# A graph layer with counts as matrix products: six banks counted among the products in front, tables of 26 or 24 pairs, words widened on ScalarE, and the layer norm in two parts

## The diff under test

The first six banks of a chunk, not four, are counted between the products of the chunk before, and the half sums are placed behind later banks. The tables cover 26, 24, 26, 24 and 26 pairs (the last with one of padding) where each of the five covered 25 and one of padding. Two of the casts of the keys go to ScalarE, the test that every word is covered becomes Abs and Sign on ScalarE, and the copy of the turned keys comes after bank 20. The place table has one buffer for two. In the last stage the scales of the first 32 tiles are made ahead of the last four blocks; ScalarE normalises these 32, VectorE the other 17.

```diff
-BLOCKS_B = BP // INTER
+EDGES_OF = (0, 26, 50, 76, 100, 126)
+LAST_BANK = (6, 10, 16, 20, 25)
-AHEAD = 4
-AHEAD_AT = (26, 31, 36, 41)
-HALVES_AT = (5, 9, 13, 17, 21)
-SUMS_AT = ({10: 0, 18: 1}, {6: 2, 14: 3})
-TURNS_AT = ({15: 0, 23: 1}, {11: 2, 19: 3})
+AHEAD = 6
+AHEAD_AT = (22, 27, 32, 37, 42, 47)
+HALVES_AT = (8, 12, 16, 20, 24)
+SUMS_AT = ({13: 0, 21: 1}, {9: 2, 17: 3})
+TURNS_AT = ({16: 0, 24: 1}, {12: 2, 20: 3})
+KEYS_COPY_AT = 20
+COVER_AT = 4
-ACT_TILES = 2
+FRONT = 8
+ROOT_AT = 20
 ...
+            def widen_words(c):                      # ScalarE
+                act.wait_ge(words_split, c * 3 + 3)
+                nc.scalar.copy(lo_f[0:PAIRS, :], lo_i[0:PAIRS, :]).then_inc(words_wide, 1)
+                nc.scalar.activation(node_f[0:PAIRS, :], node_i[0:PAIRS, :], ACT.Identity, scale=float(NT),
+                                     bias=pair_key[0:PAIRS, bass.ds(c, 1)]).then_inc(words_wide, 1)
+            def count_cover(c):
+                act.wait_ge(keys_made, c + 1)
+                nc.scalar.activation(off_middle[0:PAIRS, :], node_f[0:PAIRS, :], ACT.Abs, bias=middle[0:PAIRS, 0:1]
+                                     ).then_inc(keys_measured, 1)
+                act.wait_ge(keys_measured, c + 1)
+                nc.scalar.activation(off_middle[0:PAIRS, :], off_middle[0:PAIRS, :], ACT.Sign, scale=-1.0,
+                                     bias=middle[0:PAIRS, 1:2], accum_out=covered[0:PAIRS, bass.ds(c, 1)]
+                                     ).then_inc(cover_counted, 1)
 ...
                     copy_chunk(p * 2 + odd, odd, p * PER_PAIR + LEAD, SUMS_AT[odd])
-                    copy_keys(p * 2 + (odd + 1))
                     if odd:
                         copy_sums(p * PER_PAIR + (LEAD + PER_PAIR - 1), 0)
+                    widen_words(p * 2 + (odd + 2))
                     for k in range(AHEAD):
+                        if k == COVER_AT:
+                            count_cover(p * 2 + (odd + 2))
                         copy_bank(p * 2 + (odd + 1), k, 1 - odd)
 ...
             def even(c, p, last=False):              # VectorE
                 first = p * PER_PAIR + LEAD
-                put(first, 0, after=True)
-                put(first + 1, 1)
+                put(first)
                 mark_pair(p, 3)
-                mark_batch(c, 3)
+                mark_batch(c, 4)
                 if not last:
                     mark_pair(p, 4)
-                mark_batch(c, 4)
+                    split_words(c + 2)
                 add(first, 0, base_of(first), c + 1)
+                put(first + 1)
                 if not last:
-                    make_keys(c + 2)
                     mark_pair(p, 5)
                     mark_pair(p, 6)
-                    put(first + 2, 0)
                     mark_batch(c + 1, 0)
+                    join_keys(c + 2)
                     stage_row(c + 3)
                     stage_tile(c + 4)
                     mark_batch(c + 1, 1)
                     add(first + 1, 1, base_of(first + 1), c + 1)
+                    put(first + 2)
                     mark_pair(p, 7)
                     mark_batch(c + 1, 2)
+                    mark_batch(c + 1, 3)
                     add_chunk(c, first + 2, 0)
 ...
+            with dve.Fori(0, FRONT // OPS) as it:
+                round_blocks(it)
+            scales(0, 0, FRONT * BLOCK)
+            invert(0, 0, FRONT * BLOCK)
+            for it in range(FRONT // OPS, BLOCKS // OPS):
+                round_blocks(it)
             finish(NT - 1, 0, BLOCKS + 1, 1, LAST)
             measure(NT - 1, BLOCKS + 1, 1, LAST)
+            scales(1, FRONT * BLOCK, NT)
+            invert(1, FRONT * BLOCK, NT)
```

More of the change, by code:

```diff
@@ L96, in gnn_kernel @@
     assert G_REST_E > G_HALF and EVEN < FULL
-    assert CHUNKS * CHUNK == N and CHUNKS % 2 == 1 and LEAD == HPC and PIECES[-1][1] == CHUNKS
+    assert CHUNKS * CHUNK == N and len(EDGES_OF) == BATCHES + 1 and CHUNKS % 2 == 1 and LEAD == HPC and PIECES[-1][1] == CHUNKS
     PASSES = -(-N // G_WINDOW)
@@ L106, in gnn_kernel @@
     AHEAD_N = AHEAD * NODES
-    assert AHEAD <= RING
+    assert AHEAD * BANK <= EDGES_OF[2] and EDGES_OF[-1] == PAIRS + 1
     SPAN = 2 * P
@@ L221, in gnn_kernel @@
         sums = sb("sums", [P, D])
-        edge_dst, edge_src = lo_i[:, 0:G_TILES], hi_i[:, 0:G_TILES]
-        edge_dst_f = junk[:, 0:G_TILES]
+        edge_dst, edge_src = lo_i[:, 0:G_TILES], near[:, 0:G_TILES]
+        edge_dst_f = place[:, 0:G_TILES]
         pass_base = sb("pass_base", [P, 1])
@@ L276, in gnn_kernel @@
         prep = sem("prep")
+        words_split = sem("words_split")
+        words_wide = sem("words_wide")
+        middle_ready = sem("middle_ready")
+        keys_measured = sem("keys_measured")
+        cover_counted = sem("cover_counted")
         keys_made = sem("keys_made")
@@ L430, in _ @@
             out_blocks = out[0:BLOCKS * BLOCK * P, :].rearrange("(k t p) d -> k p t d", p=P, t=2 * BLOCK)
-            with sp.Fori(0, BLOCKS // 2) as k:
-                sp.wait_ge(out_ready, 2 * (BLOCK - ACT_TILES) * (k + 1))
-                sp.wait_ge(act_out_ready, 2 * ACT_TILES * (k + 1))
+            with sp.Fori(0, FRONT // 2) as k:
+                sp.wait_ge(act_out_ready, 2 * BLOCK * (k + 1))
                 sp.dma_start(out_blocks[k, :, :, :], xs[:, bass.ds(k * (2 * BLOCK), 2 * BLOCK), :]
                              ).then_inc(out_stored, 16)
-            sp.wait_ge(out_ready, NT - ACT_TILES * BLOCKS)
+            for k in range(FRONT // 2, BLOCKS // 2):
+                sp.wait_ge(out_ready, 2 * BLOCK * (k + 1 - FRONT // 2))
+                sp.dma_start(out_blocks[k, :, :, :], xs[:, k * (2 * BLOCK):(k + 1) * (2 * BLOCK), :]
+                             ).then_inc(out_stored, 16)
+            sp.wait_ge(out_ready, NT - FRONT * BLOCK)
             sp.dma_start(out[(NT - 1) * P:N, :], xs[0:LAST, NT - 1, :]).then_inc(out_stored, 16)
@@ L541, in copy_keys @@
                 for at, to in ((LO0, turned_lo), (KEY0, turned_key)):
-                    nc.scalar.copy(to[:, :, 0:BATCH], turn_ps[:, at:at + PAIRS].rearrange("p (b n) -> p b n", n=BATCH)
-                                   ).then_inc(keys_ready, 1)
+                    nc.scalar.copy(to[:, 0:PAIRS], turn_ps[:, at:at + PAIRS]).then_inc(keys_ready, 1)
+            def widen_words(c):
[11 more added lines that the diff above has]
+                                     ).then_inc(cover_counted, 1)
             for g in range(LEAD):
                 if g == GPC:
[L547 to L551, removed]
+                    act.wait_ge(pads_ready, 1)
+                    copy_keys(0)
+                    count_cover(0)
                 copy_sums(g, g % GPC)
@@ L560, in copy_bank, with copy_chunk @@
                                ).then_inc(banks_free, 1)
-            def copy_chunk(c, odd, first, at):
+            def copy_chunk(c, odd, first, at, more=True):
                 act.wait_ge(chunk_summed, c + 1)
@@ L568, in copy_chunk @@
                         copy_sums(first + at[k], at[k] % GPC)
+                    if k == KEYS_COPY_AT and more:
+                        copy_keys(c + 1)
             for k in range(AHEAD):
                 copy_bank(0, k, 0)
+            count_cover(1)
             with act.Fori(0, PAIRED) as p:
@@ L624, in _, with root @@
             activate(BLOCKS, 0, BLOCKS - 1, LAST)
-            act.wait_ge(root_in, 3)
-            nc.scalar.activation(rstd[:, :], rstd[:, :], ACT.Sqrt).then_inc(root_out, 1)
+            def root(part, a, b):
+                act.wait_ge(root_in, 3 + part)
+                nc.scalar.activation(rstd[:, a:b], rstd[:, a:b], ACT.Sqrt).then_inc(root_out, 1)
+            root(0, 0, FRONT * BLOCK)
             act.wait_ge(scales_ready, 1)
[L630 to L636, removed]
+            for t in range(FRONT * BLOCK):
+                if t == ROOT_AT:
+                    root(1, FRONT * BLOCK, NT)
+                nc.scalar.activation(xs[:, t, :], xs[:, t, :], ACT.Identity, scale=rstd[:, t:t + 1],
+                                     bias=lnmean_act[:, t:t + 1]).then_inc(act_out_ready, 1)
         @block.tensor
@@ L724, in count_bank @@
                 for i in range(BANK):
-                    n = (k % BPB) * BANK + i
+                    n = k * BANK + i
+                    b = max(j for j in range(BATCHES) if EDGES_OF[j] <= n)
+                    n -= EDGES_OF[b]
                     last = nc.tensor.matmul(cps[k % RING][:, i * KEYS:(i + 1) * KEYS],
@@ L876, in _ @@
             dve.wait_ge(consts_ready, 1)
-            dve.tensor_copy(iota_f[:, :], iota_i[:, :])
-            dve.tensor_copy(pair_f[:, :], pair_i[:, :])
+            dve.tensor_scalar(pair_key[:, :], pair_i[:, :], -float(NT), None, ALU.mult)
+            for i, value in enumerate((-(KEYS - 1) / 2, KEYS / 2)):
+                dve.memset(middle[:, i:i + 1], value)
             dve.tensor_copy(prow_f[:, :], prow_i[:, :])
@@ L965, in mark_pair, with put @@
```

(106 more changed lines are left out.)

108 lines of the change are left out of this document (44 added, 64 removed).

## What the kernel has to compute

```python
# x (6250, 128), edges E = 206250 (dst sorted), edge_attr (206250, 128), H = 256
msg = x[src] + edge_attr
agg = segment_sum(msg, dst, num_segments=6250)
h = relu(agg @ W1 + b1) @ W2 + b2
h = (h - mean(h)) * rsqrt(var(h) + EPS) * ln_w + ln_b          # over all elements
sub = h - gn_ms * mean(h, axis=0)
h = gelu(sub * rsqrt(mean(sub ** 2, axis=0) + EPS) * gn_w + gn_b)
y = x + (h + x)
out = (y - mean(y, -1)) / sqrt(var(y, -1) + 1e-5)
```

## Where the time went without the edit

| what | value |
|---|---|
| time, median of 3 runs | 792.62 us (791.51 to 793.69) |
| profiled execution, its own time | 792.24 us |
| its span | 790.4 us |
| busy, TensorE matmul / VectorE / ScalarE / GpSimd | 683.4 / 662.3 / 407.5 / 101.7 us |
| busy between 200 and 660 us, the same | 431.0 / 417.2 / 253.0 / 59.6 us |
| TensorE idle before the products (L760), waiting for ScalarE's copies (L558) | 25.6 us |
| TensorE idle before the banks of counts (L726), most of it waiting for tables (L1044) | 23.3 us, 12.5 us |
| one batch of tables on VectorE (L1044), low and key part | 1889 ns + 1480 ns |

### Its profile

The page is one execution under the profiler, slowest core; times in us unless marked ns, Lnnn a source line. Parts: engine busy times, 40 slices in busy tenths (PEclk is TensorE's granted clock), DMA queues, the critical chain, the costliest instruction groups (busy, mean ns, idle before and its releaser), DMA issues.

```text
span 790.4 us, 25602 instructions
## 1 busy us (share of the span) xinstructions
PE 683.4 (86%) x9447; PEld 622.5 (79%) x9447; DVE 662.3 (84%) x1173; ACT 407.5 (52%) x858; POOL 101.7 (13%) x69
## 2 busy tenths in 40 slices
PE   1974998999999999999999999999999999999650
PEld 1953887988889888888888988888888888888530
DVE  5877988989899898998989889898998989735584
ACT  1923356445564456644565445654456545525464
POOL 2142101111011110111101110011100111000000
PEclk9976899999999999999999999999999999999865
DMA  7868365256552565535655356453564536341005
GB/s 174 281 211 252 97 201 177 84 171 202 187 180 95 169 202 171 181 113 169 200 159 182 120 174 199 145 186 115 190 199 128 192 113 204 107 131 33 0 0 162
DMA packets 88985, 123.61 MB, mean 156 GB/s; under 512 B 8572, under 2 KB 84446, under 8 KB 88763
## 3 DMA queue, kind: packets, MB, share of 16 engines
q1 hardware_dynamic: 82220, 116.30, 45.8%
q0 software_dynamic: 5744, 5.38, 2.5%
q10 hardware_dynamic: 1000, 1.65, 0.8%
HBM read 119.23 MB, written 4.03 MB: 156 GB/s over the span
## 4 chain that ended last, share of the span: by engine, by line
PE 79%; ACT 6%; DVE 4%; issue 4%; DMA 3%; ACTq 1%; DVEq 1%; SPq 0%; POOLq 0%
PE bank L760 38%; PE bank L726 18%; PE bank L679 12%; ACT counts L558 5%; PE bank L820 3%; PE bank L810 3%; PE bank L651 2%; PE bank L693 2%; DMA edges<-in_edge_attr_dram 1%; DVE pool_m L1044 1%; DMA begins<-listed,tile_slot 1%; DMA agg<-in_dst_dram 1%; PE bank L708 1%; DVE pool_m L1286 1%; ACT pool_m L635 1%
## 5 line engine op out<-in xcount | busy, mean ns | idle before, releaser
L558 ACT CAST counts<-bank 128x490 fp32r<-128x490 f32 x625 | 324.1, 611 | 289.8 <-PE bank L726 288.0
L760 PE MATMUL bank<-counts,x_hi 128*128 128x250 f32 x1225 | 303.0, 288 | 25.6 <-ACT counts L558 25.6
L760 PE MATMUL bank<-counts,x_lo 128*128 128x250 f32 x1225 | 291.4, 279 | 0.0
L760 PEld LDWEIGHTS bank<-counts,x_hi 128*128 128x128 f32 x1225 | 231.7, 189 | 29.5 <-ACT counts L558 29.5
L1044 DVE TENSOR_TENSOR pool_m<-value_row,turned_lo 128x3328 bf16<-128x3328 bf16 x125 | 236.1, 1889 | 7.4 <-ACT turned_key L542 7.3
L760 PEld LDWEIGHTS bank<-counts,x_lo 128*128 128x128 f32 x1225 | 231.5, 189 | 0.0
L726 PE MATMUL bank<-pool_m 128*128 128x98 bf16 x3125 | 206.2, 211 | 23.3 <-DVE pool_m L1044 12.5
L726 PEld LDWEIGHTS bank<-pool_m 128*128 128x128 bf16 x3125 | 161.8, 99 | 56.2 <-ACT counts L558 25.0
L1044 DVE TENSOR_TENSOR pool_m<-value_row,turned_key 128x2548 bf16<-128x2548 bf16 x125 | 185.0, 1480 | 0.0
L679 PE MATMUL bank<-edges,onehot 128*32 128x128 f32 x3228 | 122.3, 286 | 3.9 <-DMA edges<-in_edge_attr_dram 3.0
L463 POOL DMA_INDIRECT near<-listed,row_slot x27 | 54.8, 2030 | 528.6 <-DVE row_slot L1008 485.2
(11 more groups left out here) (154 smaller groups left out, 395.4 us busy)
## 6 DMA issues: line engine op xcount, KB each, us to landing
edges<-in_edge_attr_dram SPq DMA_DIRECT2D x134, 768.0 KB, 5.8
out_dram<-pool_m SPq DMA_DIRECT2D x6, 512.0 KB
agg<-in_dst_dram SPq DMA_DIRECT2D x1, 768.0 KB
agg<-in_src_dram ACTq DMA_DIRECT2D x1, 768.0 KB
listed<-agg ACTq DMA_DIRECT2D x1, 768.0 KB
begins<-listed,tile_slot POOLq DMA_INDIRECT x28, 4.0
near<-listed,row_slot POOLq DMA_INDIRECT x27
pool_m<-in_L_gnn_W_dram SPq DMA_DIRECT2D x2, 128.0 KB, 2.7
```

Source lines behind the costliest of these rows:

```text
L558: nc.scalar.copy(counts[:, :, at:at + NODES], cps[k % RING][:, 0:NODES * NT].rearrange("p (n q) -> p q n", q=NT)).then_inc(banks_free, 1)
L760: last = nc.tensor.matmul(sps[:, 0:CHUNK], part[:, q, :], counts[:, q, at:at + CHUNK], start=(q == 0 and part is x_hi), stop=(q == NT - 1 ...
```

## Timing with the edit

New time over old: 0.982, so faster.

The changed kernel takes 778.18 us (median of 4 runs, 777.2 to 778.75) where the kernel before takes 792.12 us (791.51 to 793.69) beside it: 13.9 us less, a ratio of 0.982 with a 95% interval of 0.9801 to 0.9838. The profiled execution has a span of 776.5 us, 13.9 us less than the 790.4 us of before.

A forecast was written before the change was run, and what follows sets the result against it. TensorE was taken to set the main loop's time, held up once per chunk by ScalarE's copies. 792.6 less 16 us (loop) and 2.5 us (last stage) gave 774 us, 8 times in 10 between 765 and 785.

The forecast's parts named there:

- 16 us in the loop: Main loop: two banks moved under the products save an estimated 0.65 us per chunk, 16 us in 25 chunks.
- 2.5 us in the last stage: Last stage: scales for 32 tiles ready at about 768 us, so the last tile ends near 781 us, 2.5 us sooner.
- the fifth table of a chunk would be just in time for bank 20: VectorE in each chunk: lateness for bank 20 seems just avoided, as the fourth table is built from the last product on.
- a half sum: End of even chunks: placed behind the last bank, it covers most of the 1.1 us by which ScalarE's row lagged TensorE.
- 11.39 us: Even chunk from 386.65 us: TensorE's time on the other 21 banks, after 12.94 us on products with four banks among them.
- TensorE's own work: Each chunk: two banks moved add 2 x 0.25 us to the products and take 2 x 0.49 us from ScalarE's copies.
- VectorE's 1.7 us less per chunk: VectorE loses some 1.7 us per chunk (padding, four key operations); it sets the end only if the fifth table is late.
- The way to a slower kernel: Every chunk: Abs and Sign need a 1.28 us table load each, about 1.5 us net per chunk, 810 us; slower 0.05.

## Afterwards

### Why the prediction was right, and where it was not

Predicted were 774 us (765 to 785); 778.18 us were measured. The direction and the main mechanism, less waiting for ScalarE's copies in the loop, were right. The sum had two terms, 16 us in the loop and 2.5 us in the last stage; the trace has 12.7 and 0.6 us for these, and two more that the sum left out: a start 4.1 us shorter and a stretch behind the loop 3.5 us longer. That these two nearly cancel is luck, and it keeps the total as near as it is.

**The main cause: two banks moved off ScalarE's row of copies.** In a chunk ScalarE copies the banks of counts one after another, and the next products wait for the last copy. With six banks instead of four counted among the products, this wait of TensorE fell from 25.6 to 12.1 us. A second one, 10.8 us in the middle of the odd chunks, for a bank not yet copied, went altogether. The loop became 12.7 us shorter, 11 us of it in the odd chunks (25.48 to 24.48 us each). With four banks ahead again, and the half sums and the fourth table back in the places that go with them, the loop took 606.8 us, where it takes 607.9 us before and 595.2 us after the change, and the wait for the last copy was 29.6 us; the kernel took 791.21 us. This shows that the gain in the loop comes from the banks and the placement tied to them, and not from the sizes of the tables or from less work on VectorE. The two banks and the placement were not tried apart.

**The term that was mis-sized: 0.65 us per chunk, 16 us.** Measured were 0.53 us, 12.7 us over 24 chunks. Three steps behind it missed. The first is that the fifth table of a chunk would be just in time for bank 20. It was not: the fourth table can be built only when the last bank among the products has freed its buffer, then an addition and a one-hot table stood ahead of the fifth, and TensorE waited for it in every chunk, 5.5 us in all between 200 and 640 us. With the two tables made back to back this wait was gone and the loop fell by another 2.8 us, to 15.5 us below before; the time was 777.17 us, not clear of the 778.18 us. It gained no more because TensorE then waited 5.0 us longer for ScalarE's last copy. The second is that a half sum (TensorE's sum over edges' own attributes) placed behind the last bank would cover most of the 1.1 us by which ScalarE ends an even chunk late: the wait there fell only from 1.16 to 0.59 us, and the even chunk by 0.15 us. (The 11.39 us that the forecast gives TensorE for the last 21 banks of such a chunk have this wait in them.) The third is TensorE's own work, taken to stay the same when banks move: it was busy 5.3 us longer in the loop with the same matmuls (576.4 us for 571.1 us), 0.2 us per chunk. With four banks ahead it was busy 571.6 us, so this too comes with the banks and the placement; by what means, no run shows.

**VectorE's 1.7 us less per chunk** (its busy time fell by 42.4 us in all) were forecast to count only where VectorE sets the end. In the loop that holds: 2 us of operations added where VectorE waits for the buffer cost nothing (778.57 us). The same 2 us ahead of the splitting of the words cost 18 us (796.44 us): 11.6 us in the loop, since they held an addition for which TensorE's half sum waits, 1.6 us in every odd chunk, and 6.4 us ahead of the first products. So the start is where VectorE's work counts: it builds tables and keys there one after another. With the change TensorE's longest wait for a table there fell from 7.9 to 5.1 us, and the products began 4.1 us sooner in the profiled execution (2.8 to 4.1 us sooner in the traces of the six kernels, the changed one among them, that have no work added there). That the relief is the reason is argued from this; no run took it back alone. The prediction had looked at the steady part only, and had no term for the start.

**The term that was missing: +3.5 us behind the loop.** The diff has one place table where there were two. In the loop no trace shows TensorE waiting for it. For the last group it put VectorE's flag and last additions behind a turn on TensorE. TensorE idled 3.24 us for 0.77 us before and began the layers 2.5 us later behind the last product, and the clock granted to it then fell to 0.50, 1.2 GHz, for about 3 us, which cost another 1.3 us over its next 24 matmuls (6.6 us for 5.3 us). With a table of its own for that one group the kernel took 774.39 us, 3.8 us less, and from the last product to the first Gelu it took 56.2 us, as before the change. The Trainium skill, "TensorE: Matmul & The Clock Gate", section "What's actually happening", has the clock at 1.2 GHz when TensorE has been idle and at 2.4 GHz when busy; the trace agrees, with 9 matmuls in 3 us at 0.50 and 16 at 1.00.

**The last stage, 2.5 us forecast, 0.6 us measured.** The work did end sooner, by 3.0 us where the forecast had 2.5 us: from the first Gelu to the last tile 28.7 us, before 31.7 us. The stores took it back. Before, the stores of 512 KB, issued from 776 us on, kept the queue at 279 to 286 GB/s from 778 to 788 us without a gap, while the last tile was done at 783.4 us, so the transfer and not the work ended the kernel. Now they begin earlier, but run at 143 GB/s up to 768 us, and some 1.6 MB (262 GB/s for 6 us) are left for the time when the work is done:

```profile
757.00:768.00 11.00, 0.00 (x0) 0.00 (x0) 9.22 (x42) 9.94 (x27) 0.00 (x0) 0.50 0.53 143
768.00:774.00 6.00, 0.00 (x0) 0.00 (x0) 0.00 (x0) 0.00 (x0) 0.00 (x0) 0.50 0.97 262
```

These are windows of the changed kernel, with the columns busy time of the five engines, granted clock, DMA share and GB/s. The step that failed is that the kernel would end as much sooner as its last tile. A store of VectorE's tiles stood behind one of ScalarE's last tiles; with the two exchanged the stage was 1.5 us shorter in the trace, but the time was 778.87 us, not lower, and why stays open.

**The way to a slower kernel**, table loads for Abs and Sign in every chunk, did not come: the changed kernel has four table loads of 1.28 us in all, as before, none in the loop. The Trainium skill, "ScalarE: Activation LUTs", section "Table sets: the hidden batching unit", says that cheap functions such as relu, copy, identity and abs appear in every set; for Abs the trace agrees, and that Sign needs no load of its own there is shown by the trace.

### What to carry to other kernels

A buffer that comes free at a fixed point of the round starts a chain: follow it to the next wait of the engine that sets the time, and count everything that stands in it, small tables and additions too. Whether work on an engine that is not the bottleneck costs anything is a matter of what stands behind it and not of the engine's busy share, so ask which result the bottleneck engine needs next before placing it. When a double buffer is given up, look at the prologue and the epilogue as well as the loop, and where the last stage stores its results, compare the bytes still to be stored at the end with the rate of the stores, not only the end of the work.

### What the runs showed of the hardware

A gap of 3.24 us behind a stretch in which TensorE had little to do was followed by about 3 us at a granted clock of 0.50 in one trace. In another, of the same program but for its stores, a gap of 3.25 us was followed by a longer time at the low clock (0.55, 0.50 and 0.81 in three windows of 3 us, and 24 matmuls in 7.7 us for 6.6 us). A gap of 0.85 us at the same place left the clock at 1.00 (24 matmuls in 5.3 us). So one and the same wait costs a varying time after it. Ten operations of 125x8 on VectorE, each waiting for the one before, took 2.01 us, 0.2 us each, about as long as the operations of 128x1 and smaller that make the kernel's flag (seven from 681.97 to 683.14 us). Stores of 512 KB on one queue reached 279 to 286 GB/s in windows of 2 us. TensorE's busy time for the same 8474 matmuls of the loop depends on their order: 571.1 and 571.6 us in the two kernels with four banks of counts among the products, 576.4 us with six, and 573.1 us with six and the tables made back to back.
